# Attention and expert layer on eight cores: heads' outputs transposed by the tensor engine, thirteen tiles of x ahead of the scatters, exponentials first in the scalar engine's steps

**Profiler page.** One profiled execution on the slowest core, in us unless ns is written; L12 is line 12 of the kernel. 1 busy time (PEld: TensorE's weight loads), 2 busy tenths in 40 slices (PEclk: granted clock), 3 DMA queues, 4 the chain that ended last, 5 costly groups with the idle time before them and its releaser, 6 DMA issues.

```text
span 431.4 us, 11695 instructions; the slowest of 8 cores (419.0 to 431.4 us)
## 1 busy us (share of the span) xinstructions
PE 350.0 (81%) x3978; PEld 242.3 (56%) x3994; DVE 292.9 (68%) x521; ACT 205.5 (48%) x438; POOL 176.4 (41%) x128
## 2 busy tenths in 40 slices
PE   0547898788888788889887755899999999999990
PEld 0536676667776666667765534555555554445440
DVE  2546888788889588888898983444455353376386
ACT  1544777777787487777876554132222222000000
POOL 0024445315443353154432213056664622096384
PEclk9979999999999899999999985899999999999996
DMA  7980695994988949949798289348994579899974
GB/s 203 331 316 26 113 161 125 162 205 90 166 142 157 208 55 177 192 112 167 131 146 113 27 137 186 95 130 170 197 231 147 87 166 318 290 296 314 317 291 195
DMA packets 43721, 76.48 MB, mean 177 GB/s; under 512 B 19985, under 2 KB 20114, under 8 KB 43026
## 3 DMA queue, kind: packets, MB, share of 16 engines
q0 software_dynamic: 13152, 30.94, 39.4%
q1 hardware_dynamic: 27776, 36.22, 33.6%
q10 hardware_dynamic: 2738, 8.59, 5.7%
HBM read 71.80 MB, written 18.61 MB: 210 GB/s over the span
## 4 chain that ended last, share of the span: by engine, by line
PE 49%; DMA 13%; DVE 12%; issue 10%; ACT 9%; SPq 3%; DVEq 2%; another core or an unknown queue 1%; ACTq 0%; POOLq 0%
PE psA L551 18%; PE psB L441 10%; ACT PP L979 8%; PE psP L472 7%; DMA W<-g_d 6%; DVE nmx L672 6%; DMA W<-wq 5%; PE psA L455 4%; PE psP L526 3%; DMA g_d<-VO,QX 2%; PE psB L494 2%; PE psB L489 1%; PE psB L424 1%; PE psB L419 1%; SPq L296 1%
## 5 line engine op out<-in xcount | busy, mean ns | idle before, releaser
L979 ACT ACTIVATE PP<-psA,nmx 128x288 bf16<-128x288 f32 x256 | 112.9, 502 | 49.6 <-DVE nmx L672 48.6
L672 DVE TENSOR_REDUCE nmx<-psA 128x2 f32<-128x576 f32 x128 | 94.6, 749 | 12.7 <-PE psA L460 12.3
L321 POOL TENSOR_SCALAR QX<-X,stats,rstd 128x1024 bf16<-128x1024 f32 x14 | 52.9, 3781 | 111.1 <-ACT rstd L956 111.1
L551 PE MATMUL psA<-W,QX 128*128 x357 | 82.1, 379 | 1.7 <-issue 1.1
L441 PE MATMUL psB<-QX,W 128*128 128x128 bf16 x1024 | 69.5, 223 | 8.8 <-DVE W L652 4.8
L441 PEld LDWEIGHTS psB<-QX,W 128*128 128x128 bf16 x1024 | 61.0, 100 | 10.7 <-issue 10.6
L989 ACT COPY PP<-psP 128x768 bf16<-128x768 bf16 x64 | 52.0, 812 | 23.5 <-PE psP L472 19.8
L455 PE MATMUL psA<-KV,QX 64*128 64x288 bf16 x256 | 38.7, 294 | 25.2 <-ACT PP L979 22.8
L551 PEld LDWEIGHTS psA<-W,QX 128*128 128x128 bf16 x368 | 35.2, 98 | 39.1 <-issue 1.0
L472 PE MATMUL psP<-c_bf,PP 128*128 128x128 bf16 x576 | 51.0, 227 | 5.0 <-ACT PP L979 4.1
L393 POOL TENSOR_TENSOR W<-W 128x1024 f32<-128x1024 f32 x15 | 35.2, 2357 | 23.6 <-DVE W L837 23.5
(11 more groups left out here) (127 smaller groups left out, 481.1 us busy)
## 6 DMA issues: line engine op xcount, KB each, us to landing
W<-expert_t POOLq DMA_DIRECT2D x8, 2048.0 KB
W<-x_halo SPq DMA_DIRECT2D x20, 512.0 KB, 14.6
y<-W ACTq DMA_DIRECT2D x15, 512.0 KB, 9.2
X<-x_halo SPq DMA_DIRECT2D x14, 512.0 KB, 8.5
W<-wq SPq DMA_DIRECT2D x4, 1024.0 KB, 17.6
xn_d<-QX SPq DMA_DIRECT2D x16, 256.0 KB, 4.9
W<-g_d SPq DMA_DIRECT2D x16, 256.0 KB, 18.5
PP<-wo POOLq DMA_DIRECT2D x8, 256.0 KB
```

The costliest lines, as they stand in the source:

```text
L321: E.tensor_scalar(out=xnbf[ch % 2], in0=x_ch[ch], scalar1=stats2[:, (ch % 2) * 2:(ch % 2) * 2 + 1], scalar2=rstd[:, ch % 2:ch % 2 + 1], op ...
L551: ins = E.matmul(z[:, half * 512:half * 512 + 512], xT[c % 2][:, hb * 128:(hb + 1) * 128], w, start=(hb == 0), stop=(hb == HB - 1))
L672: E.reduce_max(nmx[:, (k % 4) * 2:(k % 4) * 2 + 2], psA[:, at:at + 1024].rearrange("p (a b) -> p a b", a=2)[:, :, 0:288], axis=AX, negate= ...
L979: ins = E.activation(out=P[w % 2][:, g * 1152 + i * 288:g * 1152 + (i + 1) * 288], in_=psA[:, at + g * 512:at + g * 512 + 288], func=AF.Ex ...
```

**Starting point.**

- three runs, us: 430.55, 433.55, 432.07
- profiled execution, us: 432.99
- span of the slowest core in it, us: 431.4
- spans of the eight cores, us: 419.0 to 431.4
- busy share of the span: PE, VectorE, ScalarE, GpSimd: 81%, 68%, 48%, 41%
- attention, 130 to 235 us: PE, VectorE, ScalarE busy, us of 105: 88.42, 88.61, 76.69
- the same stretch: DMA share, GB/s: 0.88, 147
- 350 to 375 us: DMA share, GB/s: 0.89, 294
- 390 to 410 us: DMA share, GB/s: 1.02, 314
- VectorE's waits for `g_d` loads from 375 us on: 14.9 us in 7 times, the longest 4.0

**Task.**

```python
xn = layernorm(x)                                   # x: (2, 8192, 1024) f32
# attention: 16 heads of 64, 2 key/value heads, each query sees a window of 256 keys
q, k, v = xn @ Wq + bq, xn @ Wk + bk, xn @ Wv + bv
probs = softmax(einsum(q, windows(k)))
s = (probs @ windows(v)).reshape(b, s, 1024) @ Wo + bo
# expert layer: each token goes through the one of 8 experts that scores highest
chosen = argmax(xn @ gate_w.T)
g = silu(xn + xn @ expert_w[chosen].T)
x = x + s * g
```

**Modification.** PE transposes the outputs of half tile w-3 (four blocks of 128x128, into the PSUM halves that the other transposes use in turn), and ScalarE copies them to `OT`; the 32 transposing DMAs are gone. Thirteen tiles of x are loaded ahead of the wait for the scatters instead of ten, with the buffers of x and g moved to make room. In ScalarE's steps the exponentials come ahead of the copies of keys, values and probabilities. The choice of the first chunk's expert is loaded before the last steps of the attention are over, not after them.

```diff
-        x_t = [W[:, (t + 4) % 16 * 2048:((t + 4) % 16 + 1) * 2048].bitcast(F32) for t in range(NT)]
-        g_t = [W[:, 32768 + t * 1024:32768 + (t + 1) * 1024] for t in range(NT)]
+        x_t = [W[:, 8192 + t * 2048:8192 + (t + 1) * 2048].bitcast(F32) for t in range(NT)]
+        g_t = [W[:, (t + 40) % 48 * 1024:((t + 40) % 48 + 1) * 1024] for t in range(NT)]
...
+            if i == 0 and 0 <= u - 3 < NW:
+                piece["o", u - 3] = len(piece)
...
-                for w in (2 * T - 2, 2 * T - 1):
-                    if 0 <= w < NW:
-                        transpose_heads(w)
...
-            for t in range(10):
+            for t in range(13):
                 if t % 4 == 0:
                     E.wait_ge(s_z, 17 + t // 4)
                 load_xt(t)
...
-                if 4 <= t < 10:
-                    load_xt(t + 6)
+                if 3 <= t < 6:
+                    load_xt(t + 10)
...
+            def heads_transposes(w):
+                n = piece["o", w]
+                E.wait_ge(s_oev, 2 * w + 2)
+                E.wait_ge(*copied(n - 2))
+                for c in range(4):
+                    ins = E.transpose(psT[:, bank(n) + c * 128:bank(n) + (c + 1) * 128], O[w][:, c * 128:(c + 1) * 128], id_bf)
+                ins.then_inc(s_tr, 1)
...
                 if i % 2 == 0 and 0 <= u - 2 < NW:
                     weighted(u - 2, i // 2)
+                if i == 0 and 0 <= u - 3 < NW:
+                    heads_transposes(u - 3)
...
+                if T == 16 and s == 5:
+                    E.wait_ge(s_gidx, 1)
+                    chosen = load_choice(0)
                 if T == 16 and s in (3, 5):
                     ffn_transposes((s - 3) // 2)
-            E.wait_ge(s_gidx, 1)
-            chosen = load_choice(0)
             for c in range(NS):
...
+                if c == 1:
+                    heads_transposes(NW - 1)
...
+            def heads_copy(w):
+                n = piece["o", w]
+                E.wait_ge(s_tr, n + 1)
+                E.copy(out=OT[:, w * 512:(w + 1) * 512], in_=psT[:, bank(n):bank(n) + 512]).then_inc(s_tb[n % 2], 1)
...
             for T, s in STEPS:
                 u, i = 2 * T + s // 4, s % 4
+                if 0 <= u < NW:
+                    exps(u, i)
                 if s == 3 and 0 <= T + 3 < NCH:
                     kv_out(T + 3)
+                if i == 1 and 0 <= u - 3 < NW:
+                    heads_copy(u - 3)
                 if i >= 2 and 0 <= u - 1 < NW:
                     probs_out(u - 1, i - 1)
-                if 0 <= u < NW:
-                    exps(u, i)
```

More of the change, by code:

```diff
@@ L181, in build_program @@
         s_oev = sem("s_oev")
-        s_ot = [sem("s_ot0"), sem("s_ot1")]
         s_oh = sem("s_oh")
@@ L217, in build_program @@
                 piece["x", T + 3] = len(piece)
+            if i == 0 and 0 <= u - 3 < NW:
+                piece["o", u - 3] = len(piece)
             if i >= 1 and 0 <= u - 1 < NW:
                 piece["p", u - 1, i - 1] = len(piece)
-        for c in range(NS):
+            if T == 16 and s in (3, 5):
+                piece["f", (s - 3) // 2] = len(piece)
+        piece["o", NW - 1] = len(piece)
+        for c in range(2, NS):
             piece["f", c] = len(piece)
@@ L265, in store_xn @@
                 E.dma_start(out=xn_d[(ch - 1) * 128:ch * 128, :], in_=xnbf[ch % 2]).then_inc(s_xw[ch % 2], 16)
[L267 to L272, removed]
             for ch in range(3):
@@ L560, in o_proj @@
                     E.wait_ge(s_wo_in, 16 * HB)
-                    E.wait_ge(s_ot[0], 16 * NT)
-                    E.wait_ge(s_ot[1], 16 * NT)
+                    E.wait_ge(*copied(piece["o", NW - 2]))
+                    E.wait_ge(*copied(piece["o", NW - 1]))
                 if t == 1:
@@ L1026, in scalar_program @@
             for c in range(NS):
+                if c == 1:
+                    heads_copy(NW - 1)
                 ffn_silu(c)
```

**Forecast.** The prediction took the lock step of three near-full engines to bind the attention. From 432 us it took 3 for the attention, 1 for the expert's number and 3 for the last stage: 425 us, range 416 to 434.

**Outcome.** Slower: a run takes 12.8% more time than it did.

| | before | after |
|---|---|---|
| time, us, median (lowest to highest) | 432.56 (430.55 to 433.55) | 487.57 (485.49 to 493.67) |
| ratio to before, 95% interval | | 1.128 (1.121 to 1.136) |
| spans of the eight cores in the profiled execution, us | 419.0 to 431.4 | 476.3 to 487.1 |
| first matmul of the experts (its weight load), mean of the cores, us | 270.7 | 319.4 |
| from there to the issue of the last scatter | 93.6 | 95.3 |

The changed kernel is 55 us slower, and 48.7 us of that have gone by when the experts' stage begins: the attention lost most of the time. Where executions with one die at a lower clock than the other moved a run's median by over 0.5%, the undisturbed times stand beside it.

A forecast was written before the change was run, and what follows sets the result against it.

The forecast's parts named there:

- The step that failed: Attention: exponentials first shrinks most of PE's 15.6 us and ScalarE's 14.3 us waits; copies fill ScalarE's 27.3 us for maxima.
- The added work: Attention: 32 head tiles' transposes cost PE 0.34 us each, 11 us; their copies cost ScalarE 0.54 to 0.6, about 18 us.
- the other half of the sum: Attention: two thirds of PE's 21 us waits for exponentials go, 14 us; after 11 us of transposes, 3 us gained.
- The way to slower that the prediction named: Order frees little, PE's 11 and ScalarE's 18 us enter lock step, last scatter later: about 438 us; slower 0.13.
- The early load of the expert's number: Gap before the experts' matmuls: loading the first expert's number early takes off about 1 us.
- The last stage: End of kernel: three tiles of x fewer among the loads of g save 5 us, net gain 3 us.
- The 2 us that the forecast gave back to the last scatter: Last scatter, 7.65 us before: x tiles now load beside it on DMA engines 0.89 busy, costing 2 us.

**Why the prediction was wrong.**

The main cause of the 55 us is the order on ScalarE: with its order of before put back and all else as changed, the kernel took 440.14 us, and the experts began at 272.3 us and not at 319.4. With exponentials first, two short copies for which PE waits, that of keys, values and gate scores and that of the heads' outputs, stand behind exponentials that themselves wait for a maximum of scores that PE has only just made. Either copy alone, left behind, holds the attention 29 to 33 us longer than with both ahead (experts begin at 304.4 and 308.7 us, both ahead 275.3), both behind 44 us (319.4). They don't add up. The timelines suggest why, though no run shows it by itself: each closes the same loop, PE, VectorE, ScalarE, PE again, without the step of overlap that the second buffer of scores had given.

The step that failed is "with exponentials first, I expect most of both waits to shrink; the copies then fill the time in which ScalarE waits for VectorE's maxima". Both waits did shrink, PE for exponentials from 15.6 to 0.2 us in 170 and ScalarE for transposes from 14.3 to 0.9, but the time was not filled: ScalarE's wait for maxima grew from 27.3 to 54.1. The step looked at the copies of probabilities alone. The edit that put the exponentials first moved the copy of keys and values behind them too, for which PE's query projection waits at the start of the next step in the same PSUM bank; that wait was 0.2 us over the whole span before and 23.3 us with exponentials first and the heads still transposed by DMA, a kernel of 471.7 us. And the new copy of the heads stood behind the exponentials as well, where the next transposes but one need its PSUM half: 28.4 us of PE's waits in 170.

The added work was priced rightly, and it was not the cause. Four transposes took 0.38 us (0.34 forecast) and the copy 0.585 (0.54 to 0.6). With the order of before on ScalarE and the heads transposed by PE the experts began at 272.3 us against 270.7: 12 us of PE and 19 us of ScalarE cost 1.6, net of what the 32 DMAs that went may have given back (that wasn't separated). PE's wait for exponentials fell meanwhile from 15.6 to 2.1 us in 170. With only the probabilities' copies behind the exponentials it fell to 0.2, and the experts began at 275.3, no sooner. So the other half of the sum was wrong as well: that wait had been slack. Taking two thirds of it as a gain of 14 us assumed that PE sets the pace, and no row had shown it.

The way to slower that the prediction named, 438 us by the added work entering the lock step, was not the one that came.

The early load of the expert's number did about what was said: the idle time of PE ahead of the first expert matmul fell from 1.14 to 0.44 us in the slowest cores, though an idle time of 0.40 us now stands 1.4 us ahead of it.

The last stage was forecast 3 us shorter by three tiles of x fewer among the loads of `g`: 5 us there, less 2 us for the last scatter beside those tiles. VectorE's waits for `g` did fall, from 14.9 us in seven to a single one of 4.9, and the stage got no shorter: 52.1 us from the first product to the end, before and after. This is the chain of waits of the changed kernel from the last scatter on (start us, us, what):

```profile
421.54 7.35 DMA g_d<-VO,QX
...
428.96 5.62 DMA W<-g_d
...
436.04 5.95 PE psB L578 x16
441.99 3.45 PE psP L578 x16
445.44 6.91 PE psA L578 x32
```

Four tiles fit into PSUM ahead of the first product, twelve remain, at 3.45 us each 41.4 us of PE. That could have been read in the kernel before, by stages, with the same columns as above:

```profile
390.00:410.00 20.00, 19.37 (x89) 9.95 (x88) 9.31 (x8) 0.00 (x0) 9.44 (x4) 1.00 1.02 314
```

PE was busy 19.37 of 20 us there, so most of the 27.07 us that the chain gave to the loads of `g` were beside a busy PE. Not all of them: PE's last matmuls, the first line from before and the second from after, ended 10.6 us ahead of the end of the slowest core's span (431.4 us), and after the change 7.1 us (487.1).

```profile
413.70 7.07 PE L576 MATMUL psA<-PP,OT 128*128 128x512 bf16 x32
...
472.91 7.07 PE L578 MATMUL psA<-PP,OT 128*128 128x512 bf16 x32
```

Over the eight cores that time fell from 8.8 to 7.1 us, a gain of 1.7 by loads of `g` that were no longer late. It went again at the start of the twelve tiles: PE had idled 5.35 us ahead of them in the mean (1.10 before), and they took 43.6 us in place of 41.8. In the slowest core the first of them took 5.95 us in place of 3.45, with a granted clock of 0.50 from 435 to 440 us.

So what moved the end is when the first product comes, and it came later after the last scatter was issued: 10.0 us before, 14.3 after, 14.9 with the order of before and heads by PE, 15.4 with heads by DMA and exponentials first. All seven kernels with thirteen tiles ahead share this delay (14.3 to 15.8). The 2 us that the forecast gave back to the last scatter were put at the wrong place: in the slowest cores the scatter took 7.35 us (7.65 before), but the first product began 5.71 us after the first load of `g` was issued, 2.65 before. The DMA engines' share was 1.01 and 1.04 in the 10 us around that issue (425 to 435 us), where before it had been 0.80 and 0.78 (370 to 380), as it would be with the added tiles of x still under way. That the tiles of x cause it wasn't tried in a run of its own. It is 5 of the 6 us by which the spans of the kernel with the order of before and heads by PE exceed those before (432.8 against 426.5, means of the cores).

What bound the attention of the kernel before at 14.0 us per tile, with three engines at 73 to 84%, stays open.

**What to carry to other kernels.**

Before an operation is moved up in an in-order queue, list everything that falls behind it and who waits for each; a copy of 0.2 us that gives back a PSUM bank can matter more than the exponential ahead of it. A new stage in a rotation of buffers needs its emptying copy early in its engine's order. A wait of a busy engine counts as a gain only if that engine sets the pace; here 15.6 us of PE's waits fell to 2.1 under extra work and to 0.2 under the new order, and the attention was no shorter either time.

**What the runs showed of the hardware.**

Where PE paused again and again, the clock that the throttle granted it was lower: from 60 to 230 us 0.99 before and 0.98 with the order of before and heads by PE, 0.93 in the changed kernel and 0.92 with exponentials first and heads by DMA. In this last one, right after an idle time of 1.62 us, sixteen matmuls took 1.78 us at a granted clock of 0.59 (154 to 156.5 us), where the same group otherwise takes 1.05 (the two levels are 1.2 and 2.4 GHz). Not every pause does it: after 1.10 us in the changed kernel the same group took 1.05. The Trainium skill describes this in "TensorE: Matmul & The Clock Gate", section "A second HAM failure mode: psum-queue depth-cycling": in another kernel PE pauses between groups of matmuls as it cycles through PSUM, the clock swings between its levels, and throughput falls though single matmuls look right. The trace agrees with its 0.93 against 0.99. How much of the 55 us the clock gave wasn't separated; an estimate from single transposes of probabilities, 230 ns against 222, is 4% of PE's 130 busy us in 170, some 5 us.

The Trainium skill ("Perfetto Trace Analysis", section "Optimization Strategy") takes a gap that repeats on the engine that should be saturated as a sign that buffers may be short. Here the repeated gap of 0.9 to 2.0 us did stand at a PSUM half, but the buffers were enough: with the emptying copies earlier and the same two halves the experts began at 272.3 us in place of 319.4.

Transposing on PE left the DMA engines freer: with the order of before on ScalarE their share from 130 to 235 us was 0.67 in place of 0.88, and the attention, with the added work, took 1.6 us longer. What the freer DMA engines gave by themselves wasn't separated.
